# Bias of a linear layer moved from TensorE to GpSimd beside a sort on VectorE

**Profile.** How to read it: one execution, slowest core, us unless ns; L and a number is a source line. 1 busy time by engine, 2 the same in 40 slices (tenths; PEclk the granted TensorE clock), 3 DMA queues, 4 the chain that set the end, 5 groups by cost and what they waited for, 6 DMA issues and landing times. The chain is left out here.

```text
span 4547.2 us, 57082 instructions
## 1 busy us (share of the span) xinstructions
PE 3656.2 (80%) x17248; PEld 2541.0 (56%) x17320; DVE 3027.3 (67%) x4053; ACT 1430.2 (31%) x2622; POOL 584.3 (13%) x548
## 2 busy tenths in 40 slices
PE   5922346667666699999989888999978999968997
PEld 3521112222222466666656655888854888857887
DVE  6599879898898443434368544777752777765665
ACT  3300057777787322222223221000002111114444
POOL 2200010000000000000012031000012000006664
PEclk9955679888898899999989899999989999988999
DMA  2000035555565577777520035777766999964331
GB/s 73 1 0 0 10 99 196 181 197 173 177 203 197 186 238 228 234 233 230 177 73 0 25 114 211 299 298 300 306 222 227 333 338 339 338 212 100 96 87 46
DMA packets 452236, 795.52 MB, mean 175 GB/s; under 512 B 21366, under 2 KB 416593, under 8 KB 432656
## 3 DMA queue, kind: packets, MB, share of 16 engines
q1 hardware_dynamic: 411156, 719.39, 45.8%
q0 software_dynamic: 20976, 55.40, 4.3%
q10 hardware_dynamic: 19980, 19.27, 1.2%
HBM read 575.70 MB, written 221.01 MB: 175 GB/s over the span
## 5 line engine op out<-in xcount | busy, mean ns | idle before, releaser
L776 PE MATMUL acc<-wide,hot 128*128 128x512 bf16 x2140 | 585.3, 423 | 284.1 <-ACT acc L755 112.5
L992 PE MATMUL cS<-m_parts,turned 128*128 128x512 f32 x2401 | 707.7, 416 | 1.6 <-DVE turned L932 0.3
L720 DVE TENSOR_TENSOR wide<-ramp,twice 128x8192 bf16<-128x8192 bf16 x138 | 609.6, 4417 | 0.0
L776 PEld LDWEIGHTS acc<-wide,hot 128*128 128x128 bf16 x2208 | 233.2, 106 | 635.6 <-issue 498.0
L1739 PE MATMUL fA<-u_parts,f_piece 128*128 128x512 f32 x2401 | 557.5, 393 | 22.3 <-DMA f_piece<-counts 22.3
L1973 PE MATMUL rA<-u_parts,r_piece 128*128 128x512 f32 x2401 | 547.3, 390 | 14.1 <-DMA r_piece<-counts 13.9
L1739 PEld LDWEIGHTS fA<-u_parts,f_piece 128*128 128x128 f32 x2401 | 452.7, 189 | 117.8 <-DMA f_piece<-counts 23.1
L1973 PEld LDWEIGHTS rA<-u_parts,r_piece 128*128 128x128 f32 x2401 | 452.2, 188 | 109.5 <-DMA r_piece<-counts 15.3
L932 DVE CAST turned<-cT 128x512 fp32r<-128x512 bf16 x294 | 202.3, 689 | 427.6 <-PE cT L979 425.2
L992 PEld LDWEIGHTS cS<-m_parts,turned 128*128 128x128 f32 x2401 | 408.8, 190 | 58.6 <-DVE turned L932 8.9
L752 ACT ACTIVATE line<-acc 128x1024 f32<-128x1024 f32 (+1 forms) x343 | 318.5, 928 | 178.6 <-PE acc L776 177.7
(11 more groups left out here) (356 smaller groups left out, 4777.6 us busy)
## 6 DMA issues: line engine op xcount, KB each, us to landing
rows<-counts SPq DMA_DIRECT2D x49, 3200.0 KB, 12.4
counts<-line SPq DMA_DIRECT2D x270, 512.0 KB, 2.9
r_piece<-counts SPq DMA_DIRECT2D x75, 1536.0 KB, 8.4
f_piece<-counts SPq DMA_DIRECT2D x25, 3200.0 KB, 10.9
f_piece<-counts SPq DMA_DIRECT2D x25, 3072.0 KB, 10.1
r_piece<-counts SPq DMA_DIRECT2D x25, 1664.0 KB, 8.5
h_raw<-in_L_ffn_w SPq DMA_DIRECT2D x16, 1024.0 KB
rest<-p_res POOLq DMA_DIRECT2D x14, 896.0 KB, 5.2
```

Of the source, the lines that this page charges most:

```text
L720: tt(made[:, par, :, :].rearrange("p s (m a) -> p s m a", a=2), ramp[:, lowest:lowest + w].rearrange("p (o m a) -> p o m a", o=1, a=2).to_ ...
L776: last = nc.tensor.matmul(places[:, bass.ds(slot, 1), :].rearrange("p a n -> p (a n)").bitcast(fp32), hot[:, par, s, :], wide[:, par, s, : ...
L992: last = nc.tensor.matmul(pS[par][:, :, :].rearrange("p a d -> p (a d)"), tile[:, n, :], m_parts[:, b, :, :].rearrange("p a d -> p (a d)") ...
```

**Starting point.**

| what | value |
|---|---|
| time, median of 3 runs (lowest to highest) | 4551.36 us (4546.06 to 4551.65) |
| time of the profiled execution | 4548.67 us |
| its span | 4547.2 us |
| mean granted TensorE clock | 0.906 |
| busy PE, DVE, ACT, POOL over the span | 3656.2, 3027.3, 1430.2, 584.3 us |
| linear stage on PE, first transpose to the start of the sort across partitions | 41.77 to 238.14 us |

**Computes.**

```python
x = x + _L0_gnn_ref(_layernorm(x, axis=-1), edge_index_t, L0_gnn_W, L0_gnn_b)
...
def _L0_gnn_ref(node_embed, edges, W, b):
    h = node_embed @ W.T + b
    ...
def _layernorm(x, axis=-1, eps=1e-05):
    m = jnp.mean(x, axis=axis, keepdims=True)
    v = jnp.var(x, axis=axis, keepdims=True)
    return (x - m) / jnp.sqrt(v + eps)
```

**Patch.** The bias is broadcast to all partitions by its DMA, the row of ones and the bias matmul are gone, and GpSimd adds the bias to each block of x after ScalarE has stored it, four blocks behind the block it normalises. The seven reciprocals on VectorE, before at steps 4, 11, 18, 25, 32, 39 and 46 of the sort, stand at steps 5, 13, 21, 29, 37, 45 and 53.

```diff
--- before.py
+++ after.py
@@ -196,8 +196,7 @@
         PB = 7
         groups = NB // PB
         wt = k.sb(c, "wt", [P, KD, D], fp32)
-        bias = k.sb(c, "bias", [1, D], fp32)
-        ones = k.sb(c, "ones1", [P, P], fp32)
+        bias = k.sb(c, "bias", [P, D], fp32)
         sums = k.sb(c, "a_sums", [P, NB], fp32)
         below = k.sb(c, "a_below", [P, NB], fp32)
         squares = k.sb(c, "a_squares", [P, NB], fp32)
@@ -237,7 +236,7 @@
                 for j, name in enumerate(("src", "dst")):
                     sp.dma_start(node[:, j, :], k.ins[name].rearrange("(p n) -> p n", n=HELD)).then_inc(edges_in, 16)
                 sp.dma_start(wt[:, :, :], k.ins["L0_gnn_Wt"].rearrange("(t p) n -> p t n", p=P)).then_inc(w_in, 16)
-                sp.dma_start(bias[:, :], row(k.ins["L0_gnn_b"], 1)).then_inc(w_in, 16)
+                sp.dma_start(bias[:, :], row(k.ins["L0_gnn_b"])).then_inc(w_in, 16)
                 for q in range(groups - 1):
                     sp.dma_start(x[:, q * PB:(q + 1) * PB, :], k.ins["x"][q * PB * P:(q + 1) * PB * P, :].rearrange(
                         "(b p) d -> p b d", p=P)).then_inc(x_in[q], 16)
@@ -256,7 +255,6 @@
                 pool.iota(lane[:, :], [[0, 2]], base=0, channel_multiplier=1).then_inc(lane_made, 1)
                 pool.memset(x[:, NB - 1, :], 0.0).then_inc(x_zeroed, 1)
                 pool.memset(k.eps[:, :], EPS)
-                pool.memset(ones[:, :], 1.0)
                 step(pool.memset(k.ident[:, :], 0.0))
                 step(pool.affine_select(out=k.ident[:, :], in_=k.ident[:, :], compare_op=ALU.not_equal, fill=1.0,
                                         base=0, pattern=[[-1, P]], channel_multiplier=1))
@@ -264,6 +262,13 @@
                 step(pool.affine_select(out=k.valid[:, NB - 1:NB], in_=k.valid[:, NB - 1:NB], compare_op=ALU.is_ge,
                                         fill=0.0, base=LAST - 1, pattern=[[0, 1]], channel_multiplier=-1))
                 pool.sem_inc(mask_made, 1)
+
+                def biased(i):
+
+                    pool.wait_ge(h_used, i + 1)
+                    pool.tensor_tensor(x[:, i, :], x[:, i, :], bias[:, :], ALU.add)
+
+                pool.wait_ge(w_in, 32)
                 for q in range(groups):
                     pool.wait_ge(rstd_made, q + 1)
                     for i in range(q * PB, (q + 1) * PB):
@@ -271,6 +276,10 @@
                             pool.wait_ge(t_done, i - 2)
                         pool.tensor_scalar(xn[:, i % 3, :], x[:, i, :], below[:, i:i + 1], rstd[:, i:i + 1],
                                            ALU.add, ALU.mult).then_inc(xn_ready, 1)
+                        if i >= 4:
+                            biased(i - 4)
+                for i in range(NB - 4, NB):
+                    biased(i)
 
             @block.vector
             def _(dve):
@@ -341,8 +350,8 @@
                         at = 1 - at
                         s //= 2
                         stages += 1
-                        if stages % 7 == 4 and stages // 7 < groups:
-                            inverse_of(stages // 7)
+                        if stages % 8 == 5 and stages // 8 < groups:
+                            inverse_of(stages // 8)
                     size *= 2
 
                 def first_across(m, q):
@@ -457,9 +466,8 @@
                     pe.wait_ge(xnT_ready, i + 1)
                     if i >= 2:
                         pe.wait_ge(h_used, i - 1)
-                    nc.tensor.matmul(pH[i % 2], ones[0:1, :], bias[:, :], start=True, stop=False)
                     for t in range(KD):
-                        last = nc.tensor.matmul(pH[i % 2], xnT[:, i % 2, t, :], wt[:, t, :], start=False,
+                        last = nc.tensor.matmul(pH[i % 2], xnT[:, i % 2, t, :], wt[:, t, :], start=(t == 0),
                                                 stop=(t == KD - 1))
                     last.then_inc(h_done, 1)
```

**Outcome.** New time over old: 0.9929, so faster.

The changed kernel took 4518.55 us (median of 4 runs, 4515.81 to 4522.48) against 4551.5 us before: 33 us less, a ratio of 0.9929 with a 95% interval of 0.9912 to 0.9946. That is inside the predicted range of 4515 to 4556 us, 3.6 us above its lower end, and the gain is nearly three times the 12 us forecast.

A forecast was written before the change was run, and what follows sets the result against it. TensorE bounds the linear blocks before; afterwards GpSimd, held between sort pairs, takes 4 to 5 us a block while VectorE sorts. 4551 less about 11 to 12 us gives 4539 us, range 4515 to 4556 us.

The forecast's parts named there:

- TensorE as the limit, its relief as the source: Linear blocks: TensorE sets the pace at 3.58 us a block; removing the bias product, 59.7 us in 49 blocks, relieves it.
- The period without the product: Linear blocks on TensorE: 3.58 us less the product's 1.2 us, about 2.4 us a block with TensorE alone as limit.
- Most of the gain lost on GpSimd: Linear blocks beside VectorE's sort: GpSimd's work doubles to 98 operations, a block takes 4 to 5 us, losing most gain.
- one operation through for each minimum and maximum pair: GpSimd beside VectorE's lane sort: one operation per pair, from seven normalisations at 2.07 us each; a block takes two pairs.
- idle stretches of VectorE: VectorE's waits at the reciprocals, spaced eight steps apart, were to let GpSimd catch up on operations left over.
- The sum: Lane sort ends near 215 us instead of 238, last blocks drain near 227 us: 4551 less about 11 to 12 us.
- The relief: Linear stretch on TensorE: without the bias product it shortens by some 45 to 55 us, TensorE alone as limit.
- The loss to GpSimd: Linear blocks: the part of TensorE's 45 to 55 us given back to GpSimd's slower pace, by difference 33 to 44 us.
- The low clock as a way to a slower kernel: Linear stage: TensorE busy six tenths, low clock, 5 us GpSimd period, stage to some 255 us, 4568 us; slower: chance 0.14.

**Why the prediction was right, and where it was off.**

The main cause: before the change TensorE set the pace of the first 240 us, a block of the linear layer taking it 3.58 us, and VectorE stood 64.8 us at its reciprocals until the deviations of the next group were there. The last one before, 28.8 us behind the one ahead of it, shows it:

```profile
188.13 0.20 DVE L325 RECIPROCAL a_rstd<-a_sd 128x7 f32<-128x7 f32 x1 [14.60 <-ACT a_sd L401]
```

Without the product a block takes TensorE 2.14 us or less. Within a group the blocks then come every 2.6 to 3.2 us, at the pace that GpSimd has beside the sort, and at that pace the deviations are always there in time: 0.2 us of the waiting is left. With the product put back beside the rest of the change, the kernel took 4551.63 us, as before; with the reciprocals alone moved, 4554.95 us against 4554.52 us; with the reciprocals alone moved back in the changed kernel, 4515.38 us. With the product kept but fed 128 rows, nothing moved to GpSimd, the waits fell to 13.8 us and the kernel took 4500.72 us against 4552.18 us. So what counts is the time that a block takes TensorE, and not the product as such.

The predicted direction and source of the gain came true. Its size did not: 12 us were forecast and 33 us measured.

- **TensorE as the limit, its relief as the source.** Right. VectorE's waits fell from 64.8 to 0.2 us, and TensorE was through with the last block near 192 us instead of 238 us.
- **The period without the product, put at 2.4 us.** Too long. A block took TensorE 2.14 us while the matmuls were slow and less where they were fast. The estimate subtracted the 1.2 us of the product and took the other matmuls as fixed, but four of them that took 2.08 us in every block before took 1.91 us or 1.03 us in most blocks afterwards.
- **Most of the gain lost on GpSimd.** The direction was right and the mechanism was not. The step that failed is that GpSimd gets one operation through for each minimum and maximum pair of the sort, drawn from seven normalisations in a row at 2.07 us each. An addition and a normalisation in turn take 2.70 us for both, in one pair. The rule does hold for normalisations in a row: with the additions left out they averaged 2.16 us each, against 1.52 us with additions between them. So GpSimd needed no idle stretches of VectorE. Once started it waited only 7 us for reciprocals, and it was done with the last addition at 196.3 us, 9 us before the sort within the lanes. The price is paid by VectorE instead: the 126 wide instructions of the sort within lanes went from 137.2 to 167.8 us, and with the additions left out (no bias at all) to 139.0 us, with the kernel at 4486.58 us.
- **The sum.** Forecast was a lane sort that ends near 215 us and last blocks that drain near 227 us, so 11 to 12 us of gain. Measured: the last block leaves TensorE near 192 us, the lane sort ends after it, at 205.2 us, and sets the gain, 64.6 - 30.6 = 34 us. Both terms were mis-sized, and in the same direction. The relief was reckoned on TensorE, 45 to 55 us, but what counted was VectorE's wait, which went whole. Without it the sort of before would have ended at 238.6 - 64.8 = 173.8 us, and with the additions left out it did end at 176.0 us. The loss to GpSimd, by difference 33 to 44 us in the forecast, was 30.6 us.
- **The low clock as a way to a slower kernel.** The granted clock did fall where the forecast looked for it, and it cost nothing. The windows of the kernel after, 160 to 180 us (length, busy PE, PEld, DVE, ACT, POOL, granted clock, DMA):

```profile
160.00:180.00 20.00, 13.46 (x35) 8.78 (x36) 19.80 (x15) 4.10 (x11) 18.58 (x12) 0.50 0.00 0
```

At half the clock TensorE is still idle for a third of the stretch and VectorE is full. A block comes every 3.17 us there, set by the stretched pairs on VectorE that let GpSimd's two operations through. The price put on this way, a stage of some 255 us, was also too low for its own terms: 49 blocks at 5 us from 40 us on end near 285 us.

The rival that the moved reciprocals bring the gain is ruled out by the three runs named first: the reciprocals moved alone brought nothing, moved back they took nothing, and with them moved and the product back the gain was gone. That VectorE and GpSimd slow each other is shown; by which path is not. The Trainium skill (SBUF — State Buffer, "Who interferes with whom") says that a VectorE instruction with two SBUF inputs contends with a GpSimd instruction that reads SBUF, and (the same page, "Summary: rules for kernel authors") that the second to issue is blocked until the first has finished. The trace agrees in kind: the exchanges have two SBUF inputs, a maximum grows from 0.98 to 1.51 us beside an addition and a normalisation, and GpSimd was fast where VectorE stood still, with 0.72 us for an addition in the run with product and additions together and 0.55 us for a normalisation before the change. It does not show full blocking: a pair (1.92 us), an addition and a normalisation would take 3.19 us one behind the other, and together they take 2.70 us.

**What to carry to other kernels.**

A wait of 64.8 us on the engine beside the limiting one is a reserve: work that slows that engine by 30 us can still come out ahead, and the gain is the wait removed less the slowdown. That holds where the wait goes whole and that engine then sets the end. Before work is moved off TensorE, compare the duration of one and the same matmul across stretches and kernels (here 2.08 and 1.03 us for the same four). Feeding the same product 128 rows instead of one gained 51 us against the 33 us of moving it. When two engines contend, time the pattern that the change will have, since a row of equal operations did not show what two kinds in turn would do: 2.07 us for each of seven normalisations in a row, 2.70 us for an addition and a normalisation together.

**What the runs showed of the hardware that was not expected.**

**A one-row product went with a slow TensorE.** In all three kernels that were timed with it (the one before, the one with only the reciprocals moved, the one with the product put back) the matmuls around it kept their long durations (634 ns was both the shortest and the median of the 196 weight matmuls), although before the change TensorE was busy 176.25 of the 197 us of the linear stage; with 128 rows in the same place four weight matmuls fell from 2.08 to 1.03 us. The two durations fit the two levels of the clock, 1.2 and 2.4 GHz. In the kernel before, the level also rose as soon as the product was over: 16 transposes took 3.68 us from 238.14 us, and the next eight 1.10 us from 242.94 us, against 1.97 us for eight where the granted clock reads 0.50 (270.61 us). That the rows are the reason is argued from these pairs and not isolated: the run with 128 rows also changed the values in the tile, from 1 to 1/128. Even with the clock still low, two bias matmuls over 128 rows took 1.06 us (1.22 us behind a pause) and two over one row 1.22 us: one row was not cheaper. The Trainium skill (TensorE: Matmul & The Clock Gate, "Why this matters for your kernels") says the like of 32 rows, which take as long as 128; no run here had 32.

**The granted clock can read 1.00 where TensorE is at the low level.** The windows of the kernel before give 1.00 for the whole linear stage:

```profile
41.00:238.00 197.00, 176.25 (x392) 104.19 (x392) 130.12 (x133) 69.13 (x248) 59.77 (x49) 1.00 0.00 0
```

yet its four weight matmuls took 2.08 us in every block, twice the 1.03 us that they took in the changed kernel at its fastest. The 16 transposes at 238.14 us, 0.23 us each with the column at 1.00, took about as long each as the eight at 270.61 us with the column at 0.50. In the kernel after the column also reads 1.00 at 45 to 50 us, where four matmuls took 1.91 us, and 1.00 at 70 to 72 us, where they took 1.03 us. The column starts at 1.00 and first drops after 62 us there, and only after 244 us in the kernel before. In these traces the durations are the better witness until the column has changed once.
